# A two-layer feature-interaction network: 512-column chunks, more split tiles, and GpSimd as a second engine for their remainders

## What was changed

The chunks become 32 of 16 samples, 512 columns each, and the loops are written out. Of the 16 layer-1 tiles of a chunk, 14 are split and 2 are in full precision. Four groups of products are made with `hid_a` (tiles 0 to 7, `raw_a0` and `raw_a1`) and `hid_b` (tiles 8 to 15, `raw_b0` in two turns and `raw_b1`). The remainders of tiles 0 to 7 and of the last two split tiles, ten in all, are subtracted by GpSimd, in `rest`, between its gathers; VectorE makes the other four, from `raw_b0`, which lies in PSUM. `x4`, `hid_a`, `hid_b`, `xs_lo` and `xs_hi` lie in SBUF. The product of the fields that are 16 apart (`prod16`) is made in PSUM, out of a copy that ScalarE puts there. There is one buffer for each part of a chunk, so a chunk's rounding and its remainders wait for the last matmul of the chunk before (`s_z1`).

```diff
-NB = 32
+NB = 16
 NCH = B // NB
 C = NB * D
...
+NTILES = 2 * NS
+NSPLIT = NTILES - 2
+A0, A1, B0A, B0B, B1S = range(0, 4), range(4, 8), range(8, 10), range(10, 12), range(12, 14)
+GRING, LRING, HRING, DRING, QRING, SRING = 8, 3, 2, 3, 4, 4
+AHEAD = 5
...
+        hid_a = sb("hid_a", [P, C])
+        hid_b = sb("hid_b", [P, C])
+        prod0 = sb("prod0", [P, HT, C])
+        raw_a0 = sb("raw_a0", [P, HT, C])
+        raw_a1 = sb("raw_a1", [P, HT, C])
+        raw_b1 = sb("raw_b1", [P, HT, C])
+        part_hi = sb("part_hi", [P, NSPLIT, C], F32R)
+        part_lo = sb("part_lo", [P, NSPLIT, C], F32R)
...
+        z0_ps = ps("z0_ps", [P, C])
+        z1_ps = ps("z1_ps", [P, C])
+        tower_ps = ps("tower_ps", [P, 3, C])
+        raw_b0 = ps("raw_b0", [P, 2, C])
+        misc = ps("misc", [P, C])
+        prod16 = misc[:, 0:C2]
...
         @block.gpsimd
+            def rest(tiles, raw):
+                return pool.tensor_tensor(flat(part_lo[:, tiles.start:tiles.stop, :]), flat(raw),
+                                          flat(part_hi[:, tiles.start:tiles.stop, :]), ALU.subtract)
+
+            pool.wait_ge(s_rows, 1)
+            for c in range(AHEAD):
                 for i in range(NBQ):
+                    gather(c, i)
+            for c in range(NCH):
+                more = c + AHEAD < NCH
+
+                pool.wait_ge(s_hi_a0, c + 1)
+                if c:
+                    pool.wait_ge(s_z1, c)
+                rest(A0, raw_a0[:]).then_inc(s_lo_a0, 1)
+                if more:
+                    gather(c + AHEAD, 0)
+                    gather(c + AHEAD, 1)
+                pool.wait_ge(s_hi_a1, c + 1)
+                rest(A1, raw_a1[:]).then_inc(s_lo_a1, 1)
+                pool.wait_ge(s_hi_b1, c + 1)
+                rest(B1S, raw_b1[:, 0:2, :]).then_inc(s_lo_b1, 1)
+                if more:
+                    gather(c + AHEAD, 2)
+                    gather(c + AHEAD, 3)
...
         @block.scalar
+            def round_parts(c, tiles, raw, ready, done):
+
+                act.wait_ge(ready, c + 1)
+                if c:
+                    act.wait_ge(s_z1, c)
+                nc.scalar.activation(flat(part_hi[:, tiles.start:tiles.stop, :]), flat(raw),
+                                     ACT.Copy).then_inc(done, 1)
...
+            def stage(c):
+                nxt, more = c + 1 < NCH, c + 2 < NCH
+                round_parts(c, A0, raw_a0[:], s_raw_a0, s_hi_a0)
...
+                if nxt:
+                    round_16(c + 1)
+                if c:
+                    copy_z1(c - 1)
+                round_parts(c, A1, raw_a1[:], s_raw_a1, s_hi_a1)
+                round_parts(c, B0A, raw_b0[:], s_raw_b0a, s_hi_b0a)
+                if nxt:
+                    hidden_a(c + 1)
+                round_parts(c, B1S, raw_b1[:, 0:2, :], s_raw_b1, s_hi_b1)
+                if nxt:
+                    direct_0(c + 1)
...
+                round_parts(c, B0B, raw_b0[:], s_raw_b0b, s_hi_b0b)
+                if c >= 2 and c % 2 == 0:
+                    copy_z2(c // 2 - 1)
+                if more:
+                    xa_to_psum(c + 2)
+                if nxt:
+                    hidden_b(c + 1)
...
         @block.vector
+            def layer0(c):
+                dve.wait_ge(s_x4[c % 2], 64 * (c // 2 + 1))
+                dve.wait_ge(s_lo[c % LRING], 64 * (c // LRING + 1))
+                if c:
+                    dve.wait_ge(s_prod0u, c)
+                dve.tensor_tensor(prod0[:], four(x4[:, c % 2, :]), xs_lo[:, c % LRING, :, :], ALU.mult).then_inc(s_prod0, 1)
...
+            def product_a0(c):
+                dve.wait_ge(s_hid_a, c + 1)
+                if c:
+                    dve.wait_ge(s_lo_a0, c)
+                dve.tensor_tensor(raw_a0[:], four(hid_a[:]), xs_lo[:, c % LRING, :, :], ALU.mult).then_inc(s_raw_a0, 1)
+
+            def product_a1(c):
+                dve.wait_ge(s_hi[c % HRING], 64 * (c // HRING + 1))
+                if c:
+                    dve.wait_ge(s_lo_a1, c)
+                dve.tensor_tensor(raw_a1[:], four(hid_a[:]), xs_hi[:, c % HRING, :, :], ALU.mult).then_inc(s_raw_a1, 1)
+
+            def product_b0(c, half, ready):
...
+                dve.tensor_tensor(raw_b0[:], two(hid_b[:]), xs_lo[:, c % LRING, 2 * half:2 * half + 2, :],
+                                  ALU.mult).then_inc(ready, 1)
+
+            def product_b1(c):
+                if c:
+                    dve.wait_ge(s_lo_b1, c)
+                    dve.wait_ge(s_full, c)
+                dve.tensor_tensor(raw_b1[:], four(hid_b[:]), xs_hi[:, c % HRING, :, :], ALU.mult).then_inc(s_raw_b1, 1)
+
+            def rest_b0(c, tiles, hi, lo):
+                dve.wait_ge(hi, c + 1)
+                if c:
+                    dve.wait_ge(s_z1, c)
+                dve.tensor_tensor(part_lo[:, tiles.start:tiles.stop, :], raw_b0[:],
+                                  part_hi[:, tiles.start:tiles.stop, :], ALU.subtract).then_inc(lo, 1)
...
+            def stage(c):
+                nxt = c + 1 < NCH
+                product_a0(c)
+                if nxt:
+                    layer0(c + 1)
+                    prod_16(c + 1)
+                product_a1(c)
+                if nxt:
+                    parts_16(c + 1)
+                else:
+                    sum_z2(NCH // 2 - 2)
+                    spread_z2(0)
+                product_b0(c, 0, s_raw_b0a)
+                product_b1(c)
+                if c >= 2 and c % 2 == 0:
+                    layer2(c // 2 - 1)
+                rest_b0(c, B0A, s_hi_b0a, s_lo_b0a)
+                product_b0(c, 1, s_raw_b0b)
+                if c:
+                    sum_direct(c - 1)
+                if c >= 3 and c % 2 and nxt:
+                    sum_z2((c - 3) // 2)
+                rest_b0(c, B0B, s_hi_b0b, s_lo_b0b)
...
         @block.tensor
+            def with_hi(c, tiles, ready, first=False):
+                pe.wait_ge(ready, c + 1)
+                for t in tiles:
+                    pe.matmul(z1_ps[:], w1_hi[:, t, :], part_hi[:, t, :], start=first and t == tiles.start, stop=False)
+                    pe.matmul(z1_ps[:], w1_lo[:, t, :], part_hi[:, t, :], start=False, stop=False)
+
+            def with_lo(c, tiles, ready, ends=False):
+                pe.wait_ge(ready, c + 1)
+                for t in tiles:
+                    last = pe.matmul(z1_ps[:], w1_hi[:, t, :], part_lo[:, t, :], start=False,
+                                     stop=ends and t == tiles.stop - 1)
+                return last
+
+            def full(c):
+                pe.wait_ge(s_raw_b1, c + 1)
+                for t in range(NTILES - NSPLIT):
+                    last = pe.matmul(z1_ps[:], w1_full[:, t, :], raw_b1[:, 2 + t, :], start=False, stop=False)
+                last.then_inc(s_full, 1)
...
+            def stage(c):
+                nxt, pair = c + 1 < NCH, c >= 2 and c % 2 == 0
+                if c == 0:
+                    with_hi(c, A0, s_hi_a0, True)
+                if nxt:
+                    layer0(c + 1)
+                if c:
+                    pe.wait_ge(s_z1e, c)
+                    with_hi(c, A0, s_hi_a0, True)
+                if pair:
+                    layer2_q(c // 2 - 1)
+                with_hi(c, A1, s_hi_a1)
+                with_lo(c, A0, s_lo_a0)
...
+                with_hi(c, B0A, s_hi_b0a)
+                full(c)
+                if pair:
+                    layer2_sum(c // 2 - 1)
+                with_hi(c, B1S, s_hi_b1)
+                with_lo(c, B0A, s_lo_b0a)
+                with_lo(c, A1, s_lo_a1)
+                with_hi(c, B0B, s_hi_b0b)
...
+                with_lo(c, B0B, s_lo_b0b)
+                with_lo(c, B1S, s_lo_b1, True).then_inc(s_z1, 1)
```

More of the change, by code:

```diff
@@ L159, in build @@
+        s_wt = sem("tower_weights_loaded")
         s_ids = sem("ids_loaded")
         s_rows = sem("rows_ready")
[L161 to L162 removed]
+        s_gather = [sem(f"rows_gathered{i}") for i in range(GRING)]
+        s_store = [sem(f"x_stored{i}") for i in range(SRING)]
         s_x4 = [sem(f"x4_loaded{i}") for i in range(2)]
[L164 to L165 removed]
@@ L166, in build @@
[L166 to L177, removed]
+        s_xab = [sem(f"xab_loaded{i}") for i in range(2)]
@@ L178, in build @@
+        s_lo = [sem(f"xs_lo_loaded{i}") for i in range(LRING)]
+        s_hi = [sem(f"xs_hi_loaded{i}") for i in range(HRING)]
+        s_xq = [sem(f"xq_loaded{i}") for i in range(QRING)]
+        s_fold = sem("weights_folded")
+        s_xa = sem("xa_in_psum")
+        s_prod0 = sem("prod0_ready")
+        s_prod0u = sem("prod0_used")
         s_p16 = sem("prod16_ready")
-        s_round16 = sem("round16_ready")
+        s_r16 = sem("round16_ready")
         s_parts16 = sem("parts16_ready")
-        s_p16u = sem("parts16_used")
@@ L185, in build @@
+        s_hi_a1 = sem("hi_a1_ready")
+        s_hi_b0a = sem("hi_b0a_ready")
+        s_hi_b0b = sem("hi_b0b_ready")
+        s_hi_b1 = sem("hi_b1_ready")
+        s_lo_a0 = sem("lo_a0_ready")
```

(218 more changed lines are left out.)

536 lines of the change are left out of this document (189 added, 347 removed).

## The computation

```python
B, F, D = 512, 32, 32        # x: (B, F, D), looked up in 32 tables
def cin(x, Ws, bs):          # W0: (128, 32*32), W1: (128, 64*32), W2: (1, 64*32)
    h, directs = x, []
    for i, (W, b) in enumerate(zip(Ws, bs)):
        z = einsum('bhd,bmd,ohm->bod', h, x, W.reshape(O, H, F))
        z = relu(z + b[None, :, None])
        if i < 2: h, direct = z[:, :O // 2], z[:, O // 2:]
        else:     direct = z
        directs.append(direct)
    return concatenate(directs, axis=1).sum(-1)
h = concatenate([cin(x, Ws, bs), dense_ctx], axis=1)     # (512, 129 + 16)
h = relu(h @ W_top1 + b_top1)                            # 512 wide
h = relu(h @ W_top2 + b_top2)                            # 256 wide
y = h @ W_top3
```

## Baseline

| | before |
|---|---|
| time, median of 3 (lowest to highest) | 625.1 us (624.65 to 626.42) |
| span of the profiled execution | 621.6 us |
| first matmul starts | 30.39 us |
| last layer-1 matmul of the last chunk starts | 602.51 us |
| TensorE busy (matmul) | 579.0 us, 93% |
| VectorE busy | 534.8 us, 86% |
| ScalarE busy | 295.0 us, 47% |
| GpSimd busy | 324.6 us, 52% |
| busy in 200 to 300 us: PE, VectorE, ScalarE, GpSimd | 100.00, 95.83, 52.33, 86.55 us |
| granted TensorE clock in 200 to 300 us | 1.00 |

### One profiled run, no edit

The page is one execution under the profiler, slowest core; times in us unless marked ns, Lnnn a source line. Parts: engine busy times, 40 slices in busy tenths (PEclk is TensorE's granted clock), DMA queues, the critical chain, the costliest instruction groups (busy, mean ns, idle before and its releaser), DMA issues.

```text
span 621.6 us, 6234 instructions
## 1 busy us (share of the span) xinstructions
PE 579.0 (93%) x1888; PEld 318.9 (51%) x1888; DVE 534.8 (86%) x317; ACT 295.0 (47%) x255; POOL 324.6 (52%) x135
## 2 busy tenths in 40 slices
PE   0068999999999999999999999999999999999998
PEld 0023555556555555555555555555555555555456
DVE  1327999999999999999999999999999999999920
ACT  0034637372644637472735546373727456365222
POOL 5773888894999989888787969600000000000000
PEclk9997999999999999999999999999999999999997
DMA  6879795939496885949494967859393958606000
GB/s 183 187 170 210 161 209 114 208 100 199 99 206 128 177 171 134 209 95 202 102 204 94 206 139 163 183 122 200 91 207 86 202 104 187 135 0 136 0 0 1
DMA packets 39102, 88.93 MB, mean 143 GB/s; under 512 B 9226, under 2 KB 19850, under 8 KB 39086
## 3 DMA queue, kind: packets, MB, share of 16 engines
q1 hardware_dynamic: 32816, 83.98, 63.5%
q0 software_dynamic: 4096, 2.11, 1.9%
q10 hardware_dynamic: 2174, 2.65, 1.4%
HBM read 84.51 MB, written 4.20 MB: 143 GB/s over the span
## 4 chain that ended last, share of the span: by engine, by line
PE 86%; DMA 3%; POOL 2%; DVE 2%; SPq 2%; ACT 2%; issue 1%; DVEq 0%
PE z_ps L693 49%; PE z_ps L702 29%; POOL gathered L280 2%; PE z_ps L729 2%; PE q_ps L741 1%; DMA xq<-x_fields 1%; DMA gathered<-in_table,rows_sb 1%; PE z0b_ps L752 1%; PE z_ps L802 1%; SPq L336 1%; DVE raw L611 1%; DVE prod L558 1%; ACT hid L422 1%; ACT part_hi L408 1%; SPq L330 1%
## 5 line engine op out<-in xcount | busy, mean ns | idle before, releaser
L693 PE MATMUL z_ps<-prod,w_sb 128*128 128x512 f32 x752 | 338.4, 596 | 31.3 <-DVE prod L558 31.3
L280 POOL DMA_INDIRECT gathered<-in_table,rows_now x96 | 274.8, 2863 | 41.9 <-issue 27.4
L693 PEld LDWEIGHTS z_ps<-prod,w_sb 128*128 128x128 f32 x752 | 142.0, 191 | 188.0 <-issue 182.2
L408 ACT ACTIVATE part_hi<-raw 128x1536 fp32r<-128x1536 f32 (+1 forms) x64 | 115.6, 1807 | 82.7 <-DVE raw L611 82.3
L634 DVE TENSOR_TENSOR part_lo<-raw,part_hi 128x1536 fp32r<-128x1536 f32 (+1 forms) x64 | 137.5, 2148 | 8.5 <-ACT part_hi L408 8.5
L422 ACT ACTIVATE hid<-z_ps,bias_sb 32x1024 f32<-32x1024 f32 (+1 forms) x90 | 99.6, 1107 | 56.5 <-PE z_ps L729 55.4
L702 PE MATMUL z_ps<-part_hi,w_hi 128*128 128x512 f32 x240 | 93.8, 466 | 0.0
L558 DVE TENSOR_TENSOR prod<-x,xs_lo 128x2048 f32<-128x2048 f32 x32 | 72.0, 2286 | 21.9 <-DMA xs_lo<-x_fields 21.9
L702 PE MATMUL z_ps<-part_hi,w_lo 128*128 128x512 f32 x240 | 76.9, 396 | 0.0
L702 PE MATMUL z_ps<-part_lo,w_hi 128*128 128x512 f32 x240 | 76.8, 396 | 0.0
L611 DVE TENSOR_TENSOR raw<-hid,xs_lo 128x2048 f32<-128x2048 f32 x32 | 73.0, 2280 | 0.0
(11 more groups left out here) (62 smaller groups left out, 232.4 us busy)
## 6 DMA issues: line engine op xcount, KB each, us to landing
xs_hi<-x_fields SPq DMA_DIRECT2D x64, 512.0 KB, 8.8
xs_lo<-x_fields SPq DMA_DIRECT2D x56, 512.0 KB, 8.6
x<-x_fields SPq DMA_DIRECT2D x64, 128.0 KB, 2.7
x_fields<-gathered SPq DMA_DIRECT2D x32, 128.0 KB, 10.3
xs_lo<-x_fields SPq DMA_DIRECT2D x16, 256.0 KB, 6.8
xq<-x_fields SPq DMA_DIRECT2D x128, 32.0 KB, 9.0
gathered<-in_table,rows_now POOLq DMA_INDIRECT x96, 7.7
w_sb<-in_w ACTq DMA_DIRECT2D x1, 512.0 KB
```

The source lines that it names most:

```text
L280: pool.indirect_dma_start(out=gathered[:, k, i, :], out_offset=None, in_=table, in_offset=bass.IndirectOffsetOnAxis(ap=rows[:, i:i + 1], a ...
L408: nc.scalar.activation(flat(part_hi, i % SRING, i), flat(raw, i % RAWS, i), ACT.Copy).then_inc(s_part_hi, 1)
L693: last = pe.matmul(out[:, half, :], weights[j], prod[:, at, j, HC * half:HC * half + HC], start=start and j == 0, stop=stop and j == 1)
```

## Forecast, written ahead of the run

GpSimd's subtractions and VectorE's two-SBUF-operand products, excluding each other, were taken as the bound: 11.4 + 11.4 + 1.5 = 24.3 us per chunk, 778 us for 32; with 30 before and 17 behind, 825 us, range 705 to 930.

## Measured

Run time went up by 32.5%.

The changed kernel takes 827.9 us (median of 4, 821.5 to 832.8), the kernel before 624.9 us (median of 4, 624.5 to 626.4). The ratio is 1.325, with a 95% interval of 1.318 to 1.332: slower by a third. The forecast was 825 us.

What follows compares the result with a forecast made beforehand.

Steps and rivals of the forecast that it cites:

- The main step: GpSimd's subtractions and VectorE's products with both operands in SBUF exclude each other: 11.4 + 11.4 us per chunk.
- GpSimd's price: GpSimd's subtraction of 5,120 elements per partition in a chunk: bounded at one to three times VectorE's 5.7 us, taken as 11.4.
- The sum per chunk: One 512-column chunk: 11.4 us products, 11.4 subtractions, some 1.5 for gathers and hand-overs queued between subtractions, 24.3 in all.
- VectorE's small operations and its remainders out of PSUM: VectorE's work besides products in a chunk: some 4.4 us, estimated by lengths; only work on PSUM operands hides behind subtractions.
- TensorE at 16 us per chunk: TensorE's 6 full and 42 rounded matmuls and some small ones per chunk: about 16 us, 512 us for 32 chunks.
- The ends: Time outside the 32 chunks: 30 us before the first matmul and 17 us behind the last chunk.
- The other side: Subtractions slip in beside VectorE without blocking; VectorE and TensorE take 16 us per chunk, kernel 590 us; faster given 6%.

## Looking back

### Why the prediction was right

The forecast was 825 us with a range of 705 to 930; 827.9 were measured. Point by point:

- **The main step**, that a subtraction of GpSimd and a product of VectorE with both operands in SBUF exclude each other, held, and it is the cause of the slowdown. It had been read from a copy of 32 elements by GpSimd in the kernel before, which took 13.06 us among such products and 0.87 us alone. That row shows GpSimd waiting for VectorE and not the reverse; that a subtraction would also hold up a product was assumed, and came true. In the changed kernel VectorE's products of 2048 elements behind the first subtraction take 5.0 us and those of 1024 elements 3.8 us, in place of 2.3 and 1.2. Summed over the groups that is 8.3 us of waiting per chunk: (3773 - 1227) x 2 + (5045 - 2280) + (2688 - 2280) ns. With x and the first layer's outputs in PSUM and nothing else changed but the copy that puts x there, all products are short and the kernel takes 609.8 us. The 218 us between the two are what the place of these operands costs.
- **GpSimd's price** had no row and was taken as twice VectorE's time, 11.4 us per chunk. Undisturbed, its subtraction of 2048 elements takes 4.6 us and that of 1024 about 2.4, so 11.6 us. The Trainium skill, GPSIMD Engine Reference, section 3.1 (Elementwise), has 4497 ns for adding 2048 elements; the trace agrees, with 4505 ns as the shortest one.
- **The sum per chunk** was 24.3 us, 11.4 of products, 11.4 of subtractions and 1.5 of gathers and hand-overs. Measured: 24.1. The exclusive work is 11.4 + 11.6 = 23.0. What makes up the remaining 1.1 us is not shown. In stretches with neither a product nor a subtraction under way VectorE is mostly at a small operation and GpSimd mostly at a gather, as around 410.3 us in the trace. The gathers do not lengthen the products by themselves: where GpSimd subtracts nothing and only gathers, or gathers and fills tiles with zeros, products take 2.28 us. VectorE's small operations and its remainders out of PSUM come to some 4.0 us (24.1 less 11.4 of products, 8.3 of waiting and 0.4 of idle time), against 4.4 in the forecast, and most of that hides behind subtractions, as it said.
- **TensorE at 16 us per chunk** held where it sets the pace. With the operands in PSUM a chunk takes 16.9 us, TensorE being busy 97% of the time, which is 16.3 us, and before the change 512 columns took 17.2. That its clock would fall was not foreseen: the mean granted clock is 0.886 in the changed kernel, where TensorE has gaps of up to 5.8 us between matmuls, and 0.993 with the operands in PSUM. Behind a gap of 4.14 us, rounded matmuls started every 0.43 us at a granted clock of 0.50 (1.2 GHz), and later every 0.23 us at 1.00 (2.4 GHz). TensorE had room for it, since the chain that ended last is 61% VectorE and only 8% TensorE.
- **The ends**, 30 and 17 us, were 27.7 us before the first matmul and 19.5 us behind the last layer-1 matmul. But the forecast had nothing for the 8.3 us from the first matmul to the first layer-1 product. The chunks made up for 3 us of that: 31 periods, 748.3 us together, and a last chunk of 27.0 us stand in place of 778. Together this is 830.8 us, the span of the profiled execution. That the forecast came within 3 us of the median is in part luck.
- **The other side**, 590 us if the subtractions slip in beside VectorE, described the kernel without the conflict: 609.8 us measured. The forecast set it aside, and the runs bear out the reason.

With these operands in PSUM, the change (smaller chunks, 14 of 16 tiles split, GpSimd at work) gains 2.4%: 609.8 against 625.2 us, ratio 0.976. It is the conflict that turns the gain into a loss. The Trainium skill, SBUF — State Buffer, section "Who interferes with whom", says that a VectorE instruction with two SBUF inputs contends with a GpSimd instruction that reads SBUF, and not with one that only writes. The runs agree on both: with the operands in SBUF no product overlapped a subtraction, but products overlapped fills of 1.8 us and kept their 2.28 us. It also says that whichever issues first gets the shared ports for the whole instruction and the other fully blocks. The whole-instruction part fits, as a product of 2048 elements that had to wait ends its own 2.2 us behind a subtraction's end. By the recorded starts the order part does not: in 12 of the 32 chunks a product that started 0.6 us ahead of a subtraction waited for all of it, 7.26 us in place of 2.28, and in three chunks with the same starts the subtraction waited. What decides it stays open.

GpSimd's help even costs more than it gives as the operands lie: when VectorE made all the remainders itself, 5.8 us more of work in a chunk, the kernel took 726.5 us. GpSimd takes 8.3 us of VectorE's time away in order to spare it 5.8.

### What to carry to other kernels

Before work goes from VectorE to GpSimd, count for VectorE's operations how many of their inputs come from SBUF. In this kernel those with two and GpSimd's subtractions, which read SBUF, added up as on one engine: 11.4 and 11.6 us made a chunk of 24.1. One input in PSUM for each of VectorE's products, worth 218 us, made the same offload pay. A long operation in a trace with no idle time before it may be waiting inside its own busy time; compare its mean with that of an equal operation elsewhere.

### What the runs showed of the hardware

Gathers issued by GpSimd feel VectorE's operands too, though in one direction: they took 0.96 us on average with the products' operands in PSUM, 1.47 beside the fills with the operands in SBUF, and 2.25 when VectorE ran products and SBUF remainders without a pause, while VectorE's products beside them kept their 2.28 us. In the changed kernel they took 1.88 us. How a gather and a product exclude each other in detail was not tried.

A waiting subtraction can be passed over. The longest single one, 8.29 us from 793.14 us on in the changed kernel, let two products of VectorE go by that both started after it, at 793.61 and 794.75. Reckoned back from its end, its own 4.5 us began at 796.92, when VectorE turned to a remainder with an operand in PSUM (796.95). The copy by GpSimd in the kernel before, which took 13.06 us, ended in the same way: it let six operations with two SBUF operands go by and ended as one with a PSUM operand started.
